# Routed FFN with a per-row condition matrix: issue of the expert weights moved from ScalarE to SyncE, and a new order of work in the lead

### Which function is being tuned?

```python
# x: (64, 64, 256); itok: (64,) in 0..30; W: (32, 256, 256); b: (32, 256)
# gate_w: (8, 256); We: (8, 256, 256); all float32
h = einsum('bti,bio->bto', x, W[itok]) + b[itok][:, None, :]    # the condition
logits = einsum('btd,ed->bte', h, gate_w)
top_val, top_idx = top_k(logits, 2)
top_w = softmax(top_val)
y_all = einsum('btd,edm->btem', h, We)                           # all 8 experts
out = x + sum over the two chosen experts of top_w * y_all
```

### What was edited?

The loads of experts 1 to 7 are issued by SyncE, among the first condition matrices and ahead of later x and W, instead of by ScalarE after its first copies; expert 0 stays on ScalarE. On ScalarE and VectorE the splits of the expert weights stand earlier among the first tiles' copies, except for bank 3 on ScalarE, which stands behind `h_copy(1)`; `we_low(4)` stands ahead of the first `add_expert`. On TensorE the first bank of tile 0 comes before `cond(1)`, and `back(1)` after the second bank.

```diff
--- before.py
+++ after.py
@@ -157,13 +157,22 @@
                     for b in range(BT):
                         load_w(g, t, b)
 
+            def load_we(n):
+                for e in EXPERTS[n]:
+                    sp.dma_start(we_f[:, :, e * D:(e + 1) * D], We[e].rearrange("(k p) m -> p k m", p=P)
+                                 ).then_inc(we_in[n], 16)
+
             sp.dma_start(cats[:], cat.rearrange("(a b) -> a b", a=1)).then_inc(cats_in, 16)
             load_x(0)
             load_x(1)
             sp.wait_ge(cats_in, 16)
             load_w(0, 0, 0)
-            for b in range(BT):
-                load_w(0, 1, b)
+            load_we(1)
+            load_w(0, 1, 0)
+            load_we(2)
+            load_w(0, 1, 1)
+            load_we(3)
+            load_we(4)
             load_x(2)
             load_x(3)
             load_group(1)
@@ -211,11 +220,6 @@
 
         @block.scalar
         def _(act):
-            def load_we(n):
-                for e in EXPERTS[n]:
-                    act.dma_start(we_f[:, :, e * D:(e + 1) * D], We[e].rearrange("(k p) m -> p k m", p=P)
-                                  ).then_inc(we_in[n], 16)
-
             act.dma_start(cats_all[:], cat.partition_broadcast(C)).then_inc(small_in, 16)
             act.dma_start(bias_sb[:], bias).then_inc(small_in, 16)
             act.dma_start(gate_sb[:], gate).then_inc(small_in, 16)
@@ -223,7 +227,7 @@
             c = act.value_load(cats[0:1, 1:2], min_val=0, max_val=C - 1)
             act.dma_start(w_sb[:, 0, 0, 1], W[bass.ds(c, 1)].rearrange("a (k p) o -> p (a k) o", p=P)
                           ).then_inc(w_in[0][0], 16)
-            load_we(0)
+            act.dma_start(we_f[:, :, 0:D], We[0].rearrange("(k p) m -> p k m", p=P)).then_inc(we_in[0], 16)
 
             def x_copy(step):
                 g, t = tiles_of(step)
@@ -272,18 +276,16 @@
             nc.scalar.activation(bias_t[:].rearrange("p n k b -> p k n b"),
                                  ps_exp[0][:, 0:K * B].rearrange("p (k n b) -> p k n b", k=K, b=BT),
                                  ACT.Copy).then_inc(pre_copied, 1)
-            for n in range(1, BANKS):
-                load_we(n)
             x_copy(1)
             we_high(0)
+            we_high(1)
             h_copy(0)
             h_high(0)
+            we_high(2)
             h_copy(1)
-            we_high(1)
+            we_high(3)
             h_high(1)
-            we_high(2)
             exp_second(0)
-            we_high(3)
             we_high(4)
             x_copy(whole(1) - 1)
             h_copy(whole(1) - 1)
@@ -402,11 +404,12 @@
             nc.vector.tensor_tensor(we_lo[:, :, 0:E], gate_f[:], we_hi[:, :, 0:E].bitcast(F32),
                                     ALU.subtract).then_inc(gatelo_ok, 1)
             we_low(0)
+            we_low(1)
             cond_sum(0)
             first_low()
-            we_low(1)
+            we_low(2)
             cond_sum(1)
-            we_low(2)
+            we_low(3)
             top_values(0)
             top_experts(0)
             top_as_float(0)
@@ -415,13 +418,11 @@
             hot_sum(0)
             inverse(0)
             weights(0)
+            we_low(4)
             for u in range(TILES):
                 add_expert(u, 0)
                 add_expert(u, 1)
                 add_expert(u, 2)
-                if u == 0:
-                    we_low(3)
-                    we_low(4)
                 add_expert(u, 3)
                 add_expert(u, 4)
                 if u == 1:
@@ -517,12 +518,13 @@
             turn(1)
             cond(0)
             back(0)
-            cond(1)
             pe.wait_ge(pre_copied, 2)
             experts(0, 0)
-            back(1)
+            cond(1)
             for u in range(TILES):
                 experts(u, 1)
+                if u == 0:
+                    back(1)
                 experts(u, 2)
                 if u == 0:
                     turn(whole(1) - 1)
```

### What did one profiled run look like?

How to read it: one execution, slowest core, us unless ns; L and a number is a source line. 1 busy time by engine, 2 the same in 40 slices (tenths; PEclk the granted TensorE clock), 3 DMA queues, 4 the chain that set the end, 5 groups by cost and what they waited for, 6 DMA issues and landing times.

```text
span 247.5 us, 4377 instructions
## 1 busy us (share of the span) xinstructions
PE 233.5 (94%) x1350; PEld 187.9 (76%) x1350; DVE 174.4 (70%) x602; ACT 41.6 (17%) x92; POOL 21.1 (9%) x24
## 2 busy tenths in 40 slices
PE   3675999999999999999999999999999999999994
PEld 2244767878878787878878787887878788888883
DVE  0249456876858686795868688585868778599885
ACT  3243223021020203002020301102030300201000
POOL 1010022001020202002020200102020100202000
PEclk9999999999999999999999999999999999999999
DMA  5999212515152351515253242615233150000001
GB/s 148 349 378 324 84 42 87 151 64 170 42 182 77 105 153 49 164 61 161 77 134 124 75 158 55 181 43 152 85 101 111 29 166 21 24 21 21 23 24 42
DMA packets 28936, 27.59 MB, mean 112 GB/s; under 512 B 2250, under 2 KB 28914, under 8 KB 28914
## 3 DMA queue, kind: packets, MB, share of 16 engines
q1 hardware_dynamic: 26354, 24.91, 33.0%
q10 hardware_dynamic: 2560, 2.41, 2.8%
HBM read 23.12 MB, written 4.19 MB: 110 GB/s over the span
## 4 chain that ended last, share of the span: by engine, by line
PE 87%; DVE 5%; ACT 3%; ACTq 3%; issue 1%; POOL 1%; DVEq 0%
PE ps_exp L501 70%; PE ps_cond L470 11%; PE ps_turn L457 3%; PE ps_back L482 3%; DVE acc L390 2%; ACTq L216 2%; DVE we_lo L397 1%; ACT we_hi L262 1%; ACT x_turn L233 1%; POOL h_lo L206 1%; ACT L233 1%; ACT h_hi L249 0%; DVE h_f L323 0%; ACTq L223 0%; ACT h_tok L240 0%
## 5 line engine op out<-in xcount | busy, mean ns | idle before, releaser
L390 DVE SCALAR_TENSOR_TENSOR acc<-ps_exp,wt,acc 128x256 f32<-128x256 f32 x224 | 107.4, 479 | 44.9 <-PE ps_exp L501 41.2
L501 PE MATMUL ps_exp<-we_hi,h_hi 128*128 128x512 f32 (+2 forms) x320 | 114.4, 358 | 4.5 <-DVE we_lo L397 4.2
L501 PE MATMUL ps_exp<-we_lo,h_hi 128*128 128x512 f32 (+2 forms) x320 | 112.5, 352 | 0.0
L501 PE MATMUL ps_exp<-we_hi,h_lo 128*128 128x512 f32 (+2 forms) x320 | 112.1, 350 | 0.0
L501 PEld LDWEIGHTS ps_exp<-we_hi,h_hi 128*128 128x128 f32 x320 | 60.4, 189 | 15.5 <-DVE we_lo L397 5.3
L501 PEld LDWEIGHTS ps_exp<-we_hi,h_lo 128*128 128x128 f32 x320 | 60.8, 190 | 8.7
L501 PEld LDWEIGHTS ps_exp<-we_lo,h_hi 128*128 128x128 f32 x320 | 60.5, 189 | 8.3
L206 POOL TENSOR_TENSOR h_lo<-h_f,h_hi 128x512 fp32r<-128x512 f32 (+1 forms) x16 | 20.1, 1259 | 204.5 <-ACT h_hi L249 204.5
L256 ACT ACTIVATE ex<-top 128x1 f32<-128x1 f32 x32 | 9.4, 294 | 142.7 <-DVE top L338 142.7
L470 PE MATMUL ps_cond<-w_sb,x_turn 128*64 128x256 f32 x256 | 33.2, 402 | 0.1
L470 PEld LDWEIGHTS ps_cond<-w_sb,x_turn 128*64 128x64 f32 x256 | 17.5, 141 | 10.5 <-issue 3.9
(11 more groups left out here) (30 smaller groups left out, 63.3 us busy)
## 6 DMA issues: line engine op xcount, KB each, us to landing
w_sb<-W_dram SPq DMA_DIRECT2D x63, 256.0 KB, 3.1
x_sb<-x_dram SPq DMA_DIRECT2D x32, 128.0 KB, 2.3
out_dram<-acc SPq DMA_DIRECT2D x32, 128.0 KB, 1.7
we_f<-We_dram ACTq DMA_DIRECT2D x8, 256.0 KB, 5.9
w_sb<-W_dram ACTq DMA_DIRECT2D x1, 256.0 KB, 3.4
bias_sb<-bias_dram ACTq DMA_DIRECT2D x1, 32.0 KB
cats_all<-cat_dram ACTq DMA_DIRECT2D x1, 8.0 KB
cats<-cat_dram SPq DMA_DIRECT2D x1, 0.2 KB
```

The lines of the kernel that those rows point to most:

```text
L390: nc.vector.scalar_tensor_tensor(out=acc[:, j, e % 2, :], in0=ps_exp[bank][:, at:at + D], scalar=wt[:, j, e:e + 1], in1=before, op0=ALU.mu ...
L501: last = nc.tensor.matmul(ps_exp[bank][:, 0:width], h[:, j, t, k, :], w[:, k, cols], start=(n == 1), stop=(n == 3 * K))
```

### How fast was the old version?

| what | before |
| --- | --- |
| time, median of 3 (lowest to highest) | 250.32 us (249.98 to 251.7) |
| the profiled execution's own time | 249.36 us |
| its span in the trace | 247.5 us |
| busy: PE, PEld, DVE, ACT, POOL | 94%, 76%, 70%, 17%, 9% |
| chain of work that ended last, by engine | PE 87%, DVE 5%, ACT 3%, ACTq 3% |
| PE busy in tenths, the first 5 of 40 slices (6.19 us each) | 3 6 7 5 9, then 9 to the end |
| DMA in GB/s, the same 5 slices | 148, 349, 378, 324, 84 |
| granted TensorE clock, every slice | 9 (90% of full speed or more) |

### What was predicted before the run?

TensorE was taken to bound the kernel from about 25 us. Tile 1's first bank moving 3.0 us earlier, less 0.3 for half pace, gave 250.3 - 2.7 = 247.6 us, range 246.4 to 249.4.

### Did it help?

Faster: a run takes 1.0% less time than it did.

| what | before | after |
| --- | --- | --- |
| time, median (lowest to highest) | 250.15 us (249.67 to 251.7) | 248.07 us (246.33 to 248.39) |
| ratio to before, with 95% interval | 1 | 0.9897 [0.9855, 0.9938] |
| the profiled execution's own time, its span | 249.36 us, 247.5 us | 248.39 us, 246.3 us |
| busy: PE, DVE, ACT | 94%, 70%, 17% | 95%, 71%, 17% |
| chain that ended last | PE 87%, DVE 5%, ACT 3%, ACTq 3% | PE 89%, DVE 3%, DMA 2%, issue 2%, ACT 1% |

The kernel became 1.0% faster, 2.1 us by the medians. The execution in the trace after is the slowest of its four, and the one before is quicker than its median, so the two traces show less of it, 1.2 us of span.

The account below looks back on a forecast made before the run.

Parts of the forecast that it names:

- TensorE bounds the kernel behind the lead: From about 25 us TensorE works without a gap, so the gain of the lead is carried unchanged to the end.
- ScalarE is freed of 3.31 us of issuing: ScalarE no longer issues six expert loads (3.31 us), so x_turn of tile 1 can run near 6.6 us instead of 9.69.
- the later x and W: Loads moved back, x of tiles 2 and 3 and later W: needed only after 18 us and should have landed.
- The condition copy of tile 0 at 9.3 us: h_tok of tile 0 on ScalarE, behind the split of bank 1, moves from 10.49 only to about 9.3 us.
- the first bank of tile 0 at 12.0: On TensorE, tile 0's first bank starts near 12.0 us instead of 13.44.
- bank 1's data, estimated to land near 8 us: Expert weights whose split on ScalarE stands ahead of h_tok of tile 0; estimated to land near 8 us.
- The first bank ahead of the second condition product, put at no cost: On TensorE the second condition product follows the first bank; the second bank then starts near 15.2 us instead of 16.20.
- 0.3 us for TensorE's half pace: Taken off the 3.0 us gain, because TensorE's half pace in the lead may stay a little into the second bank.
- the way to a slower time, 251.5 us: Idle stretches around 9 and 11 us keep TensorE at half pace through tile 1's first bank: about 5 us more matmuls.
- VectorE's row of work between the back-transposition and tile 1's first bank, 4.7 us: Bias sum, low part, tile 0's weights, last low part and first addition on VectorE: some 4.7 us before that bank.
- The 1.23 us for bank 1's low part: VectorE's low part of bank 1, 1.23 us, stands ahead of tile 0's bias sum.
- 22.0 were forecast: Tile 1's first bank on TensorE starts near 22.0 us instead of 25.03, 3.0 us earlier.

### Why the prediction came out near the measured time, with wrong parts

The main cause of the measured gain is the new order of the splits on ScalarE and VectorE. Alone, with the loads and TensorE's order as before, it brought the kernel to 247.83 us (ratio 0.991), as much as the whole change (248.07 us, 0.9897): tile 0's first bank came 2.75 us later, but the waits of 0.64, 1.34 and 2.23 us for low parts ahead of its other banks were gone. The early loads brought nothing alone (250.04 us), but beside the new splits another 3.1 us (244.72 us with both), and TensorE's new order took 3.35 us of that back. Whether TensorE's order costs as much without the new splits wasn't run.

- **TensorE bounds the kernel behind the lead, so the lead's gain is carried to the end: right.** In the traces tile 1's first bank moved by 1.18 us, the long run of matmuls behind it by 1.10 and the span by 1.2, and in the traces of the six other kernels that bank and the span moved together within 0.13 us.
- **ScalarE is freed of 3.31 us of issuing: right, but no gain by itself.** `x_turn` of tile 1 ran at 6.59 us, as forecast. With the loads alone moved the kernel took 250.04 us (0.9993 [0.9967, 1.0019]): the splits stood in their old places, and tile 1's condition matrices, now behind experts in the queue, came 2.48 us late for TensorE. The prediction looked at the later x and W, which it expected to land in time, and not at these.
- **The condition copy of tile 0 at 9.3 us and the first bank of tile 0 at 12.0: late by 0.9 us each.** They came at 10.22 and 12.92. The prediction took bank 1's data, estimated to land near 8 us, for the limit; it was expert 0's, issued at 3.61 us by ScalarE and awaited until 8.74, while SyncE's queue moved experts 1 and 2. By the Trainium skill (DMA: Bandwidth & Descriptors, section "Queues, rings and completion order") the DMA engines take turns between queues packet by packet; the landing 5.1 us after issue agrees with that, but no run here issued expert 0's load alone.
- **The first bank ahead of the second condition product, put at no cost: this step failed.** The prediction let the second bank start at 15.2 us; it started at 16.41, before the change at 16.20. Of these 1.2 us the late first bank is 0.9; the first bank and the condition product took 3.5 us instead of 3.2. But the order itself had a cost. TensorE now stood idle for 1.59 us ahead of the first bank, where the condition product could have run. With TensorE's order alone put back, the second tile's back-transposition went from 19.05 to 15.17 us, tile 1's first bank from 23.85 to 20.47, and the kernel to 244.72 us. The order costs about the same without the early loads: 250.77 us with it, 247.83 without. How the cost divides between the place of the first bank and that of the back-transposition stays open: with the back-transposition alone put ahead of the second bank, the kernel took 246.82 us, but its four executions spread from 245.77 to 248.87.
- **0.3 us for TensorE's half pace: too small.** The prediction let the half pace reach a little into the second bank. The whole second bank ran at 0.42 us for 512 columns, the level of 1.2 GHz, instead of 0.23, and took 2.64 us where 1.49 were measured at full pace: 1.15 us. Fourteen transposes of the identity, added in the two stretches in which TensorE waits (behind the first condition product and behind the first back-transposition), brought the first bank, the condition product and the second bank to full pace; these shortened by 2.7 us and the kernel from 248.07 to 245.37 us. Before the change TensorE waited 2.26 us, worked from 10.92 us on almost without a break and had full pace in the second bank, at 16.20; after it, a second stretch of waiting (1.59 us) stood behind the first (2.00), and full pace came near 18.7. The Trainium skill (TensorE: Matmul & The Clock Gate, section "What's actually happening") calls the slow clock the default that activity releases; the added transposes agree with it (0.42 us for 512 columns without them, 0.23 with them). The prediction had named idle stretches that hold the half pace as the way to a slower time, 251.5 us; it happened in part, for one bank more.
- **VectorE's row of work between the back-transposition and tile 1's first bank, 4.7 us: right, 0.3 us too long.** It measured 4.4 us (19.44 to 23.85). The 1.23 us for bank 1's low part were read from the row at 17.92 us, which is bank 2's; bank 1's, at 14.92, took the same 1.23 us. VectorE's row carried the late back-transposition to the end of the lead.

So the mechanism was right in part, and that the forecast of 247.6 us lay only 0.5 us under the measured 248.07 is partly luck. In the traces, tile 1's first bank came at 23.85 us where 22.0 were forecast, 1.85 us late: 0.9 from the start of tile 0's first bank, 0.3 from the length of that bank and the condition product, 0.9 from the second bank and the back-transposition (3.0 us, where the forecast leaves 2.1 between its 15.2 and VectorE's row), less 0.3 from that row. That leaves 1.2 us of gain between the profiled executions, where 2.7 were forecast. The medians differ by 2.1 us because the kernel before was profiled in an execution quicker than its median (249.36 us) and the changed kernel in its slowest (248.39 us). Its other executions went down to 246.33 us; what differs in them isn't known.

### What carries over to other kernels?

Moving a load earlier pays only if the engine that consumes it picks it up earlier and if what it overtakes in the queue isn't needed first: look at both ends before counting the issuer's freed time. On the engine that is to bound the kernel, don't put a piece of work whose inputs come last ahead of one that is ready; in this kernel the idle stretch cost once by itself and again by the pace of what followed. And when a change has parts on several engines, measure them apart: here the gain of two parts hid that the third cost 3.35 us.

### What did the runs show of the hardware?

The granted clock of the traces reads 1.00 in all of the lead, even where the matmuls run at half pace (512 columns in 0.42 us against 0.23); the pace has to be read from the distance of the matmuls. The moment of full pace isn't fixed by the program's early part: it came near 18.7 us in the changed kernel and after 20.26 us in the one with the back-transposition ahead of the second bank, though the two programs are the same up to the second condition product. With the splits and copies alone moved, TensorE worked without a break from 13.67 us and had full pace only near 19.8 us. The changed kernel with fillers and the one with TensorE's order put back also spread less from execution to execution, 0.43 and 0.45 us against 2.06 in the changed kernel and 3.10 with the back-transposition alone put forward. That the early waits of TensorE make that spread wasn't shown, and the kernel before, at full pace by 16.20 us, spread by 2.03 us. Of nineteen executions of it taken beside the other kernels, the three longest (251.32 to 251.7 us) had a granted clock of 0.993 instead of about 1.00. Expert 0's load, issued at 3.6 us in each, was awaited until 7.94 to 8.74 us in the five traces of kernels that issue the other experts' loads on SyncE.
